# Moving the write of a row of softmax maxima from ScalarE to VectorE in a fused graph-and-experts kernel

## The chip, the cores and the metric

The kernel runs on one core of a Trainium2 chip. The metric is the time on the device in microseconds (us), here of that one core. The median of three runs of the kernel before is 1174.0 us, the lowest 1167.98 and the highest 1193.85.

## The reference

The input is 1250 rows of 512 numbers and 20000 edges. Two layers are computed, each with a layer norm ahead of it and a residual around it:

```python
# layer 1: mean over the edges, two products, batch norm, relu
h = aggr @ W_l.T + b_l + x @ W_r.T
x = x + relu(batch_norm(h) * gamma + beta)
# layer 2: each row goes to 2 of 4 experts; an expert is a transformer block
scores = einsum("htd,hsd->hts", q, k) / sqrt(D)        # 8 heads of 64
scores = where(mask, scores, -1e9)                      # keys of the other choice are hidden
a = softmax(scores, axis=-1)
o = einsum("hts,hsd->htd", a, v) @ opw.T + opb
x1 = xf + o;  out_e = x1 + gelu(ln(x1) @ w1.T + b1) @ w2.T + b2
```

What matters for the change is the softmax. For each query row its maximum over the keys has to be subtracted ahead of the exponential.

## The kernel before, in words

The graph layer and the routing of rows to experts fill the first third of the span. Then come four expert bodies, one after another. How many 128-row tiles an expert got is known only on the chip, so every engine's program holds five variants of a body (arms) and branches to the one that fits. An arm whose rows fit into 512 columns is a short body, the others are long. In this run one of the four bodies is long. It has 10 tiles (8 and 2, one group for each of the two choices) and 1280 columns, and it lies at about 640 to 1000 us of the span. Its columns are cut into three spans of 512, 512 and 256 (`spans`, `ns` = 3), and the attention of one head is `nx` = 18 steps: 16 with 512 queries and one tile of keys, 2 with 256 queries.

The engines run their own programs in order, and each waits on semaphores that the others raise. In one step g of a head in a long body:

- TensorE (`attend`, from line 1666) multiplies the probabilities of step g with the values (`high_sums`), those of step g-1 that are rounding remainders (`low_sums`), and makes the turned scores of step g+2 (`scores_t`, two matmuls, lines 1617 and 1619). Beside that it makes the plain scores of the next head (`scores`, line 1585), from which the maxima are taken, and half a piece of the next pair's projection (`project_beside`, line 1540).
- ScalarE (`exponentials`, from line 1092) makes the exponential twice from the bank of turned scores, once in 16 bits (`p_hi`, line 1078) and once in 32 bits (`p_all`, line 1081). At some steps it brings a projected piece out of its bank (`high_chunk`, lines 1051 and 1054).
- GpSimd takes the difference of the two (`p_lo`, line 790).
- VectorE (DVE; `attend`, from line 2462) takes the maxima of the plain scores of the next head (`maximum`, line 2420). It also normalises heads that are done (lines 2446 and 2447), makes the remainders of projected pieces (`low_chunk`, lines 2376 and 2379), and copies query and key halves into the operands of the next head: `head_high` (lines 2404 and 2405) and four parts of `head_rest` (line 2412).

The maximum is not subtracted by an instruction of its own. It is a row of the query operand: row `SHIFT` = 96 of `q_hi` holds the negated maximum (plus log 32), the same row of `k_hi` holds ones, and the matmul at line 1617 adds their product to the scores. To get there, VectorE writes the negated maxima as a column per tile (`neg_max`, line 2427). TensorE turns the columns into a row on one partition of a bank (`maxima_row`, line 1601; spans 0 and 1 at step `row_beside` = 13, span 2 at step 14), and an engine copies that row with the constant added into `q_hi`: this is `copy_maxima`, one instruction per span, on ScalarE at line 1066. It waits for `s_row` and raises `s_rowt`. TensorE waits for `s_rowt` ahead of the third span's turn (its bank is that of the first), and ahead of the turned scores of the next head.

The ScalarE program issues `copy_maxima` for spans 0 and 1 at step 14, behind that step's exponentials, and for span 2 at step 15. The first head's rows are copied ahead of the attention (line 1223), the other seven beside the head before them. Heads come in pairs: slot 0 and slot 1. Beside a head that prepares slot 1 the four `head_rest` copies stand at step 0 (`rest_steps`), and the projection of a later pair goes along, except for the last pair. Beside a head that prepares slot 0 the four copies stand at steps 5, 9, 14 and 14, with no projection. TensorE starts the next head's turned scores only when the fourth copy has been done (`s_qkc`, line 1612), and ScalarE waits for the same at the first projected piece (line 1114).

In short bodies the row is copied by a function of its own (`row_of`, line 1143).

## Time and profile before

| | |
|---|---|
| median of 3 runs | 1174.0 us |
| profiled execution | 1182.2 us, its span 1180.5 us |
| TensorE matmul busy | 963.5 us, 82% of the span |
| VectorE busy | 708.9 us, 60% |
| ScalarE busy | 514.6 us, 44% |
| GpSimd busy | 499.4 us, 42% |
| mean granted TensorE clock | 0.91 of full speed |

The span is the time from the first to the last instruction of the profiled execution. That execution's own time is 1.7 us more than its span, and it is 8.2 us above the median of the three runs. Busy shares are means over stages with different limits, so they don't say what a change in one stage is worth.

### The profile page before, as it was taken

To read this page: it belongs to the slowest core of one execution; us is meant where nothing else is said; L and a number is where in the kernel's file an instruction comes from. 1 tells how busy PE (TensorE), PEld (TensorE's weight loads), DVE (VectorE), ACT (ScalarE), POOL (GpSimd) and SP (SyncE) were. 2 spreads that over 40 slices of the span, in tenths; PEclk is the share of its full clock that TensorE was granted. 3 is DMA by queue.
4 is the path that set the end of the run, shared out by engine and by line. 5 is a ranking of instruction groups with operands and counts; after the bars stand their busy time and mean duration, and the time that the engine had idled before them with its cause. 6 is when DMAs were issued, how large, how long until landed. Compare 5 with 4: busy or idle time off the path is not lost.

```text
span 1180.5 us, 24797 instructions
## 1 busy us (share of the span) xinstructions
PE 963.5 (82%) x7212; PEld 566.1 (48%) x7213; DVE 708.9 (60%) x1659; ACT 514.6 (44%) x996; POOL 499.4 (42%) x455
## 2 busy tenths in 40 slices
PE   3898788999963877788778698898988889887775
PEld 2555565788822334334344344554545445433433
DVE  4597533544176677657667566565647448748743
ACT  2300211322162456345563535767768842436531
POOL 2101432454265853313442024666658752307531
PEclk9988898999985977899859799999999999999997
DMA  5492000000155631430105310000000042210011
GB/s 166 107 272 70 2 2 3 0 0 1 31 185 159 190 113 37 172 113 23 51 19 198 123 54 19 2 1 2 2 2 2 20 156 91 86 38 2 1 35 37
DMA packets 34883, 76.36 MB, mean 65 GB/s; under 512 B 8204, under 2 KB 8502, under 8 KB 34475
## 3 DMA queue, kind: packets, MB, share of 16 engines
q1 hardware_dynamic: 26122, 55.91, 15.3%
q0 software_dynamic: 8320, 16.49, 4.4%
q10 hardware_dynamic: 288, 2.10, 0.5%
q8 instruction: 76, 1.25, 0.4%
q14 instruction: 77, 0.62, 0.2%
HBM read 49.06 MB, written 26.70 MB: 64 GB/s over the span
## 4 chain that ended last, share of the span: by engine, by line
PE 60%; issue 12%; DVE 11%; ACT 8%; POOL 5%; DMA 1%; SPq 1%; ACTq 1%; DVEq 1%; POOLq 0%
PE bank L1499 14%; PE bank L1341 9%; PE bank L1381 6%; PE bank L1540 4%; PE bank L1728 4%; POOL p_lo L790 3%; PE bank L1375 2%; PE bank L1635 2%; PE bank L1303 2%; PE bank L1585 2%; ACT p_all L1081 2%; PE bank L1617 2%; DVE mx L2576 2%; PE bank L1619 1%; DVE mx L2420 1%
## 5 line engine op out<-in xcount | busy, mean ns | idle before, releaser
L790 POOL TENSOR_TENSOR p_lo<-p_all,p_hi 128x512 f16<-128x512 f32 (+2 forms) x240 | 257.1, 1088 | 222.0 <-ACT p_all L1081 221.1
L2105 DVE TENSOR_SCALAR oh_src<-iota,edge 125x1250 f16 x178 | 103.5, 582 | 101.8 <-PE bank L1341 99.3
L1078 ACT ACTIVATE p_hi<-bank 128x512 f16<-128x512 f32 (+2 forms) x240 | 132.3, 551 | 43.1 <-PE bank L1769 27.9
L1081 ACT ACTIVATE p_all<-bank 128x512 f32<-128x512 f32 (+2 forms) x240 | 131.8, 549 | 4.6 <-POOL p_lo L790 4.4
L2420 DVE TENSOR_REDUCE mx<-bank 128x1 f32<-128x512 f32 x144 | 89.5, 656 | 40.4 <-PE bank L1585 40.1
L1341 PE MATMUL bank<-oh_src,oh_dst 125*125 x534 | 110.5, 362 | 3.1 <-DVE oh_dst L2107 2.0
L1341 PEld LDWEIGHTS bank<-oh_src,oh_dst 125*125 x534 | 71.3, 145 | 42.1 <-issue 20.7
L1728 PE MATMUL bank<-hT,w 128*128 128x512 f16 x288 | 77.9, 407 | 16.4 <-DVE halves L2537 6.9
L1635 PE MATMUL bank<-v_hi,p_hi 128*128 128x65 f16 x832 | 68.4, 200 | 26.0 <-ACT p_hi L1078 24.5
L1635 PEld LDWEIGHTS bank<-v_hi,p_hi 128*128 128x128 f16 x832 | 50.3, 100 | 81.0 <-ACT p_hi L1078 52.0
L1635 PE MATMUL bank<-v_hi,p_lo 128*128 128x65 f16 x832 | 67.7, 199 | 17.8 <-POOL p_lo L790 15.3
L1499 PE MATMUL bank<-w,hT 128*128 128x512 f16 x264 | 64.5, 397 | 6.3 <-DVE hT L2341 6.3
L1649 PE MATMUL bank<-v_lo,p_hi 128*128 128x64 f16 x832 | 66.7, 198 | 0.0
L1540 PE MATMUL bank<-hT,w 128*128 128x512 f16 (+1 forms) x288 | 59.7, 350 | 3.6 <-DVE halves L2379 2.3
L1499 PE MATMUL bank<-w,oT 128*128 128x512 f16 x264 | 61.8, 384 | 0.0
L693 POOL TENSOR_TENSOR at_lo<-a_turn,at_hi 125x500 f32 (+1 forms) x30 | 29.5, 1014 | 68.2 <-ACT at_hi L907 68.2
L988 ACT ACTIVATE t<-bank,ep 128x256 f32<-128x256 f32 x44 | 21.3, 564 | 79.0 <-PE bank L1932 79.0
L1617 PE MATMUL bank<-q_hi,k_hi 97*128 97x512 f16 x144 | 54.6, 379 | 0.6
L1619 PE MATMUL bank<-q_both,k_both 128*128 128x512 f16 x144 | 54.5, 378 | 0.0
L2576 DVE TENSOR_REDUCE mx<-bank 128x1 f32<-128x128 f32 (+2 forms) x96 | 49.1, 551 | 8.0 <-PE bank L1742 7.4
L897 ACT COPY a_row<-bank 125x512 f32<-125x512 f32 (+1 forms) x30 | 13.4, 529 | 92.9 <-PE bank L1354 92.9
L1635 PEld LDWEIGHTS bank<-v_hi,p_lo 128*128 128x128 f16 x832 | 42.9, 101 | 22.8 <-POOL p_lo L790 22.6
(335 smaller groups left out, 2022.5 us busy)
## 6 DMA issues: line engine op xcount, KB each, us to landing
w_stage<-in_ew_dram SPq DMA_DIRECT2D x40, 512.0 KB, 5.0
lists<-zeros SPq DMA_DIRECT2D x1, 10340.0 KB
x_in<-lists SPq DMA_DIRECT2D x15, 517.0 KB, 7.5
x_mem<-lists SPq DMA_DIRECT2D x3, 1024.0 KB, 6.1
x_mem<-lists SPq DMA_DIRECT2D x1, 2560.0 KB, 10.6
out_dram<-x_mem SPq DMA_DIRECT2D x10, 250.0 KB
table<-rows SPq DMA_DIRECT2D x5, 449.8 KB
big<-in_x_dram SPq DMA_DIRECT2D x10, 224.0 KB
```

The costliest lines, as they stand in the source:

```text
L790: nc.gpsimd.tensor_tensor(p_lo[:, b % NPB, 0:cn], p_all[:, b % NP32, 0:cn], p_hi[:, b % NPB, 0:cn], ALU.subtract).then_inc(s_lo, 1)
L1078: nc.scalar.activation(p_hi[:, b % NPB, 0:cn], stb[b % 2][:, 0:cn], ACT.Exp).then_inc(s_exp, 1)
L1081: nc.scalar.activation(p_all[:, b % NP32, 0:cn], stb[b % 2][:, 0:cn], ACT.Exp).then_inc(s_all, 1)
L1341: last = nc.tensor.matmul(ab[k][0:TT, 0:cn], oh_dst[:, bass.ds(slot, 1), i, :], oh_src[:, bass.ds(slot, 1), i, c0:c0 + cn], start=False, s ...
L1499: last = nc.tensor.matmul(bank, lhs(a, c), rhs(b, c), start=(n == 0 and c == 0 and bias is None), stop=(n == 2 and c == chunks - 1))
L1540: last = nc.tensor.matmul(bank[:, 0:cn], w16[:, a, c * 3 * D + side * D + j * P:c * 3 * D + side * D + (j + 1) * P], hT[b][:, c, c0:c0 + c ...
L1617: nc.tensor.matmul(stb[g % 2][:, 0:cn], k_hi[0:SHIFT + 1, hd, kt * P:(kt + 1) * P], q_hi[0:SHIFT + 1, hd, c0:c0 + cn], start=True, stop=False)
L1635: last = nc.tensor.matmul(bank[:, t * HC:(t + 1) * HC], probs[:, t * P:(t + 1) * P], v_hi[:, kt, cols], start=first and t == 0, stop=True, ...
L1728: last = nc.tensor.matmul(pp[0][:, 0:nt * P], w16[:, a, c0:c0 + P], hT[b][:, c, 0:nt * P], start=k == 0, stop=k == 3 * KC - 1)
L2105: nc.vector.tensor_scalar(oh_src[:, bass.ds(slot, 1), i, 0:N].rearrange("p a n -> p (a n)"), iota[:, :], edge[:, 0, i, bass.ds(g, 1)], Non ...
L2420: nc.vector.tensor_reduce(mx[:, hd, t, s:s + 1], sbk[i % 2][:, 0:cn], AX.X, ALU.max).then_inc(s_mx, 1)
L2576: nc.vector.tensor_reduce(mx[:, hd, t1 + t, s:s + 1], sbk[i % 2][:, 0:cn], AX.X, ALU.max).then_inc(s_mx, 1)
```

## The change

In long bodies the copy of the row of maxima is taken out of ScalarE's program and put into VectorE's. ScalarE's activation with a bias becomes VectorE's `tensor_scalar` with an added constant. The operands and the semaphores stay the same, and so does everything on TensorE.

On VectorE spans 0 and 1 are copied at step 13, right behind the last maxima, and span 2 at step 14. Those `head_rest` copies that stand at step 14 (the third and the fourth, beside a head that prepares slot 0) now come behind the copy of span 2, where before they came ahead of it in the program. The first head's three copies come ahead of `owners`, `head_high(1)` and the four `head_rest(1)`. Short bodies keep their copy on ScalarE; only the tallies of the semaphore are carried on.

```diff
--- before.py
+++ after.py
@@ -1058,16 +1058,6 @@
                         projected.skip(2 * ns)
                         split.skip(2 * ns)
 
-                def copy_maxima(hd, part):
-
-                    for s in part:
-                        c0, cn = spans[s]
-                        act.wait_ge(s_row, rowed.at(s + 1))
-                        nc.scalar.activation(q_hi[SHIFT:SHIFT + 1, hd, c0:c0 + cn], sbk[s % 2][0:1, 0:cn],
-                                             ACT.Identity, bias=raised[0:1, 0:1]).then_inc(s_rowt, 1)
-                    if ns - 1 in part:
-                        rowed.skip(ns)
-
                 def exponential(x, x0):
 
                     s, c0, cn, kt, k, nk = shape.items[x % nx]
@@ -1100,10 +1090,6 @@
                     for g in range(n):
                         exponential(g, x0)
                         beside, i = heads[g // nx][1], g % nx
-                        if beside is not None and i == row_beside(nx) + 1:
-                            copy_maxima(beside, range(0, min(2, ns)))
-                        if beside is not None and i == row_beside(nx) + 2:
-                            copy_maxima(beside, range(2, ns)) if ns > 2 else None
                         for s, at in turns:
                             if at + 2 == g:
                                 high_heads(j, s, turned_bank(s))
@@ -1220,7 +1206,6 @@
                         copy_value(t)
                     high_weights(e, NWP - 1)
                     valued.skip(nt)
-                    copy_maxima(0, range(ns))
                     act.wait_ge(s_given, e + 1)
                     exponentials([(0, 1)], 0, None, (), 1)
                     act.wait_ge(s_scat, 16 * 2 * NT)
@@ -1228,6 +1213,7 @@
                         exponentials([(1, 0), (0, 1)], nx, j, (), j + 2)
                     exponentials([(1, 0), (0, 1)], nx, H // 2 - 2)
                     exponentials([(1, None)], nx, H // 2 - 1, range(QKV_P))
+                    rowed.skip(H * ns)
 
                 nc.scalar.activation(unread[:, :], ident[32:64, 0:1], ACT.Gelu, scale=1.0)
                 act.wait_ge(s_sT, scored.at(0))
@@ -2304,6 +2290,7 @@
             dve.sem_inc(s_hsplit, 2)
             nc.vector.tensor_copy(ep_ln1[:, :].unsqueeze(1), epar[:, 0:1, L1W:BQ]).then_inc(s_ln1, 1)
             seconds = Tally(dve, "dve_seconds", 0)
+            rowed = Tally(dve, "dve_rowed", 0)
             steps = Tally(dve, "dve_steps", 0)
             scored = Tally(dve, "dve_scored", 0)
             maxed = Tally(dve, "dve_maxed", 2)
@@ -2323,7 +2310,7 @@
             gelued = Tally(dve, "dve_gelued", 0)
             mixed = Tally(dve, "dve_m2", 0)
             parts = Tally(dve, "dve_parts", 0)
-            counts = [heads, seconds, steps, scored, maxed, scored_t, summed, exact, high_o, normal_o, affine, attn, x1_done, normed,
+            counts = [heads, seconds, rowed, steps, scored, maxed, scored_t, summed, exact, high_o, normal_o, affine, attn, x1_done, normed,
                       turned, gelued, mixed, parts, sides]
 
             def step(ins):
@@ -2366,6 +2353,16 @@
             def expert_dve(e, shape):
                 spans, nt, nx, np = shape.spans, shape.nt, shape.nx, shape.np
                 ns, nq = len(spans), len(shape.queries)
+                def copy_maxima(hd, part):
+
+                    for s in part:
+                        c0, cn = spans[s]
+                        dve.wait_ge(s_row, rowed.at(s + 1))
+                        nc.vector.tensor_scalar(q_hi[SHIFT:SHIFT + 1, hd, c0:c0 + cn], sbk[s % 2][0:1, 0:cn],
+                                                math.log(RAISE), None, ALU.add).then_inc(s_rowt, 1)
+                    if ns - 1 in part:
+                        rowed.skip(ns)
+
                 def low_chunk(k, pair, bank):
 
                     side, (c0, cn) = k % 2, spans[k // 2]
@@ -2474,17 +2471,24 @@
                         (hd, beside), i = parts[g // nx], g % nx
                         if g == nx:
                             scored_t.skip(nx)
-                        if beside is not None and (before or g >= nx):
-                            if i == 0:
-                                head_high(beside)
-                            for part, at in enumerate(rest_steps(nx, beside)):
-                                if i == at:
-                                    head_rest(beside, part)
+                        copies = beside is not None and (before or g >= nx)
+                        if copies and i == 0:
+                            head_high(beside)
+                        for part, at in enumerate(rest_steps(nx, beside)):
+                            if copies and at == i and at <= row_beside(nx):
+                                head_rest(beside, part)
                         if before and g == 1:
                             normalise_heads(0, nq - 1, 0)
                         if beside is not None:
                             for k in scores_beside(nx, i):
                                 maximum(beside, k)
+                            if i == row_beside(nx):
+                                copy_maxima(beside, range(0, min(2, ns)))
+                            if i == row_beside(nx) + 1 and ns > 2:
+                                copy_maxima(beside, range(2, ns))
+                        for part, at in enumerate(rest_steps(nx, beside)):
+                            if copies and at == i and at > row_beside(nx):
+                                head_rest(beside, part)
                         for s, at in turns:
                             if at + 3 == g:
                                 low_of(s)
@@ -2654,6 +2658,7 @@
                     high_o.skip(H // 2 - 1 + nq)
                     heads.skip(H // 2 - 1 + nq)
                     seconds.skip(H // 2)
+                    rowed.skip(H)
                 else:
                     for p in range(AHEAD // 2, np):
                         for q in range(2):
@@ -2667,6 +2672,7 @@
                         for i in range((t - 1) * nx // (nt - 1), t * nx // (nt - 1)):
                             maximum(0, i)
                     exact.skip(nt)
+                    copy_maxima(0, range(ns))
                     owners(e, nt)
                     head_high(1)
                     for part in range(4):
```

## Rows read from the trace of the kernel before

**Rows 1.** The page: busy time, share of the span and count, by engine.

```profile
PE 963.5 (82%) x7212; PEld 566.1 (48%) x7213; DVE 708.9 (60%) x1659; ACT 514.6 (44%) x996; POOL 499.4 (42%) x455
```

**Rows 2.** The page: the chain that ended last, shares of the span by engine.

```profile
PE 60%; issue 12%; DVE 11%; ACT 8%; POOL 5%; DMA 1%; SPq 1%; ACTq 1%; DVEq 1%; POOLq 0%
```

**Rows 3.** Groups by line and form, ACT: count, busy us, mean ns, idle before, releaser.

```profile
L1066 ACT ACTIVATE q_hi<-bank,spot 1x512 f16<-1x512 f32 x16 | 10.0, 669 | 6.8 <-PE bank L1601 6.5
L1066 ACT ACTIVATE q_hi<-bank,spot 1x256 f16<-1x256 f32 x8 | 3.7, 461 | 0.2
```

**Rows 4.** Timeline beside slot 1: start, us, engine, line, op, tiles, idle before, releaser.

```profile
746.18 0.82 PE L1540 MATMUL bank<-hT,w 128*128 128x256 f16 x6
...
747.35 1.25 ACT L1066 ACTIVATE q_hi<-bank,spot 1x512 f16<-1x512 f32 x2 [1.68 <-PE bank L1601]
...
748.16 0.27 PE L1601 MATMUL bank<-ident_h,neg_max 128*1 128x128 f16 x2
748.62 0.47 ACT L1051 ACTIVATE halves<-bank,ep 128x256 f16<-128x256 f32 x1
...
749.35 0.60 ACT L1078 ACTIVATE p_hi<-bank 128x512 f16<-128x512 f32 x1
749.49 0.42 DVE L2376 TENSOR_TENSOR halves<-t,halves 128x256 f16<-128x256 f32 x1 [4.24 <-ACT t L1054]
...
750.00 0.30 PE L1635 MATMUL bank<-v_hi,p_hi 128*128 128x65 f16 x4 [1.57 <-ACT p_hi L1078]
...
750.61 2.47 POOL L790 TENSOR_TENSOR p_lo<-p_all,p_hi 128x512 f16<-128x512 f32 x3 [3.35 <-ACT p_all L1081]
```

**Rows 5.** Timeline beside slot 1 of the last pair, without projection.

```profile
924.87 0.60 ACT L1078 ACTIVATE p_hi<-bank 128x512 f16<-128x512 f32 x1
...
926.13 2.47 POOL L790 TENSOR_TENSOR p_lo<-p_all,p_hi 128x512 f16<-128x512 f32 x3 [1.44 <-ACT p_all L1081]
```

**Rows 6.** Timeline beside slot 0.

```profile
772.39 0.50 DVE L2412 COPY q_both<-halves 64x1280 f16<-64x1280 f16 x1
...
772.81 0.48 DVE L2412 COPY k_both<-halves 64x1280 f16<-64x1280 f16 x1
772.83 1.25 ACT L1066 ACTIVATE q_hi<-bank,spot 1x512 f16<-1x512 f32 x2
772.90 1.40 POOL L790 TENSOR_TENSOR p_lo<-p_all,p_hi 128x512 f16<-128x512 f32 x1 [0.36 <-ACT p_all L1081]
...
774.75 0.30 PE L1635 MATMUL bank<-v_hi,p_hi 128*128 128x65 f16 x4 [0.84 <-ACT p_hi L1078]
...
775.37 2.47 POOL L790 TENSOR_TENSOR p_lo<-p_all,p_hi 128x512 f16<-128x512 f32 x3 [1.06 <-ACT p_all L1081]
...
776.93 0.39 PE L1617 MATMUL bank<-q_hi,k_hi 97*128 97x512 f16 x1
```

**Rows 7.** Timeline of the first head's start.

```profile
713.82 1.60 ACT L1066 ACTIVATE q_hi<-bank,spot 1x512 f16<-1x512 f32 x3 [1.19 <-PE bank L1601]
...
714.78 0.16 DVE L2351 COPY place_share<-x_in 128x10 f32<-128x10 f32 x1
...
715.61 0.49 DVE L2404 COPY q_hi<-halves 64x1280 f16<-64x1280 f16 x1
...
716.83 4.22 POOL L790 TENSOR_TENSOR p_lo<-p_all,p_hi 128x512 f16<-128x512 f32 x3 [2.00 <-ACT p_all L1081]
...
717.33 1.35 DVE L2412 COPY q_both<-halves 64x1280 f16<-64x1280 f16 x1
...
718.60 1.45 DVE L2412 COPY k_both<-halves 64x1280 f16<-64x1280 f16 x1
...
720.83 0.69 ACT L1051 ACTIVATE halves<-bank,ep 128x512 f16<-128x512 f32 x1 [1.87 <-PE bank L1540]
```

**Rows 8.** Groups by line and form, DVE.

```profile
L2420 DVE TENSOR_REDUCE mx<-bank 128x1 f32<-128x512 f32 x128 | 83.5, 686 | 39.3 <-PE bank L1585 39.0
```

**Rows 9.** Groups by line and form, GpSimd.

```profile
L790 POOL TENSOR_TENSOR p_lo<-p_all,p_hi 128x512 f16<-128x512 f32 x160 | 190.8, 1213 | 130.2 <-ACT p_all L1081 129.5
```

**Rows 10.** One line of the code: duration min/median/max, first and last start, forms.

```profile
L2564 DVE CAST bias_rows<-o_rows x8: 406/416/3443, 410.0 to 1065.7; 1x512 f16<-1x512 f32 x8
```

## The prediction

> **What bounds the kernel now.** I read the page first. TensorE is busy for 963.5 us of the span against ScalarE's 514.6 [rows 1], and it holds 60% of the chain that ended last, with ScalarE at 8% and DMA at 1% [rows 2]. So no engine is full, and ScalarE in particular has time to spare; what a move off ScalarE can bring is only what other engines wait for because ScalarE's program is in order. DMA's 1% also says that no later transfer is likely to take a gain back. Next come the groups by form: the copy of the row stands there with 16 pieces of 512 (669 ns) and 8 of 256 (461 ns), 24 in all, three for each of 8 heads, and they are the long body's alone [rows 3]. Their busy time is 10.0 + 3.7 = 13.7 us, so 1.2% of the span is a ceiling for the busy time itself. Then I read the timeline around the copies, since eight events of a few us can only be judged one by one. They fall into three kinds: four beside a head that prepares slot 1, three beside one that prepares slot 0, and the first, which comes ahead of the attention. All of one kind look alike to within some 0.3 us, so one of each is shown.
>
> **Kind 1, beside slot 1 (four times).** The reader should see in [rows 4] that ScalarE stands idle for 1.68 us until TensorE's turned row is there at 747.35, though the projected piece that it has to fetch next was done at 746.18 + 0.82 = 747.0. The two copies take 1.25, the piece (748.62) and the exponential (749.35) come behind, and TensorE waits 1.57 us for that exponential, until 750.00. GpSimd is idle for 3.35 us at the same place, so it is not what would be late next. With the copies gone, ScalarE takes the piece at about 747.1 instead of 748.62, and everything behind it moves by 1.5: the exponential starts at 747.9 and TensorE can go on at 748.6, just behind its own third turn (748.16 + 0.27 = 748.43). That is 1.4 us earlier than 750.00. The copy of span 2 stood on ScalarE between this step's exponentials and the next ones (0.46 us), and goes as well, but TensorE has its own 0.8 us of projection and turned scores there, so I count nothing more. Cover on VectorE: it is idle for 4.24 us before 749.49, its next work being the remainder of that same piece. Copies of 0.69 put into it from 747.35 end at 748.65, the third (0.42) runs from 748.65 to 749.07, and the remainder starts behind it, 0.4 us earlier than now. Nobody waits for the remainder before the next even piece, three steps on. The last pair has no piece to fetch, but the same queue: the exponential at 924.87 could start when its scores are done, some 1.5 us earlier, and GpSimd's idle 1.44 us behind it shows that the probabilities were late there too [rows 5]. I take 1.4 for it as well. Sum: 4 x 1.4 = **5.6 us gained**.
>
> **Kind 2, beside slot 0 (three times).** In [rows 6] ScalarE doesn't wait ahead of its copies, but TensorE waits 0.84 us for the exponential behind them at 774.75. By the exponentials alone the turned scores of the next head (now at 776.93) could start 1.0 us earlier: `p_lo` follows `p_lo` at about 1.2 us [rows 9] from 772.90, so the second is there at 775.3 or, without the two copies in the first one's 1.40, at 775.2, and two groups of sums put the scores at 775.9. But they also need the fourth `head_rest` copy, and this is what the change moves. Today the third and fourth run at 772.39 and 772.81, at 0.50 and 0.48, while GpSimd is idle before 772.90. Afterwards VectorE does the copies first: 772.83 to 774.1, and the third, after TensorE's turn for it, until 774.5. By then GpSimd is in its next `p_lo`. What a `head_rest` copy costs beside `p_lo` can be read at the start of the body: 1.35 and 1.45 us with GpSimd at work from 716.83, against 0.49 for the same size before it began [rows 7]; the starts show that each has waited for the end of a GpSimd instruction of about 1.2 us [rows 9]. So the third runs until about 775.6 and the fourth until 776.7 to 776.8: the turned scores start at 776.8 instead of 776.93. The cover for the two copies, GpSimd's idle stretch, is gone, and the copy gate `s_qkc` becomes what ends last. Sum: 3 x 0.1 = **0.3 us gained**, with 1.0 each if the copies slip in between GpSimd's instructions and -2.2 each if both wait for two of them.
>
> The Trainium skill (SBUF — State Buffer, section on the shared port pair) says that a VectorE copy in a two-port mode and a GpSimd instruction exclude each other: whoever starts first keeps the pair for its whole instruction. This trace agrees with its 0.49 against 1.35 and 1.45, and the rule speaks against the change, since it moves two such copies from a quiet stretch into a busy one. The same page says that an instruction with one input outside these modes does not contend, which would leave the moved row copy itself, with its source in a bank, free of it.
>
> **Kind 3, the first head (once).** The three copies now stand ahead of `owners`, `head_high(1)` and four `head_rest(1)`. They end at 713.8 + 0.64 + 0.64 + 0.42 = 715.5; `owners` takes 0.8 from there (714.78 to 715.61 today), so `head_high` starts at 716.4 instead of 715.61 [rows 7]. Five of the six copies then lie beside GpSimd's `p_lo` (from 716.83) instead of two. Each of them waits for one GpSimd instruction until GpSimd has made the three that ScalarE has given it, at about 721.6; then the last two end at 722.1 and 722.5, where the fourth ended at 720.05. ScalarE's first projected piece waits for it and starts at 720.83 today, with the exponentials of the next steps queued behind. So it slips by 1.7 us, and TensorE with it: **1.7 us lost** (0 if the copies are not held, 2.9 if the last two are held once more). ScalarE's own three copies ahead of the first exponential go, but the first turned scores wait for the first copy in either kernel, so nothing comes of it.
>
> **The unknown price.** VectorE has no such instruction today: one partition, 512 numbers of 32 bits out of a bank, 16 bits out. The nearest row by source and length is the maximum over 512 out of a bank, 0.686 us [rows 8]; the nearest by shape is a cast of 1x512 out of SBUF, 0.416 [rows 10]. The source decides in my view, so I take 0.69, 0.64 from start to start. Between the two ends the copies finish up to 0.5 us sooner, which could pass on to kinds 2 and 3 only, at most 4 x 0.5 = 2.0. Against ScalarE's 0.669 [rows 3] the price is the same. VectorE gets about 16 x 0.69 + 8 x 0.42 = 14.4 us of work on 708.9. The Trainium skill (VectorE: DVE Perf Modes, section on the TRN2 errata) gives 120 cycles plus one per element from a bank for VectorE at 0.96 GHz and 172 plus one at 1.2 GHz for ScalarE, an estimate by that page of 0.66 against 0.57 us: by it each copy would be 0.09 dearer where it moves, a disadvantage for the change, but under 0.2 us for a pair.
>
> **The sum.** -5.6 - 0.3 + 1.7 = **-4.2 us**. The profiled execution would go from 1182.2 to 1178.0. It lies 8.2 above the median of the runs shown; the difference applies to the median as well, since the long body is in every run: 1174.0 - 4.2 = **1169.8 us**, 0.36% less. About 2% is what a measurement of this kernel can tell from no change, so this is a "same".
>
> **Rivals.**
> - *Slower: the fourth `head_rest` copy holds up each slot 0.* Its place is the wait for `s_qkc` ahead of the turned scores. If the two copies wait for two `p_lo` each, they end 2 x 1.2 later than in my sum, at 779.1, and three heads lose 2.2 each, and the first head 2.9: 6.6 + 2.9 - 5.6 = +3.9, 1177.9 us. It decides as soon as the fourth copy ends later than 776.9 of the old scale by more than 1.3 us. For it: one such wait each is already seen. Against it: GpSimd has only three `p_lo` there (2.47 us) and runs dry. Chance 0.18.
> - *Full gain.* If VectorE's copies are not held, kind 2 gives 3 x 1.0 and kind 3 loses nothing: -8.6, 1165.4 us. For it: the same copies take 0.5 in other places while GpSimd is in a chain of `p_lo`. Chance 0.17.
> - *Nothing.* The exponentials come earlier but `p_lo` or VectorE's maxima take the time back within the head, so the copies were never on the path: 0, 1174.0 us. For it: ScalarE is only 8% of the chain. Against it: TensorE's 1.57 us wait is for ScalarE by name, with GpSimd and VectorE both idle. Chance 0.20.
> - My forecast, between -6 and -2: 0.45.
>
> **Range.** The cases reach from -8.6 to +3.9. Their ends, with the middle of the distribution of single medians: the three runs lie 6.0 below and 19.9 above their median, and I allow some 4 us for that on either side. 1174.0 - 8.6 - 4 = 1161, 1174.0 + 3.9 + 4 = 1182. No case reaches 2% (23 us) in either direction by itself: the ceiling of gain is 13.7, and a loss of 23 would need three times what the slower rival gives. I leave 0.02 for each side for the spread of runs.
>
> **What would show it.** The row copy appears on VectorE with 24 pieces, near 0.69 and 0.42. TensorE's wait of 1.57 ahead of line 1635 shrinks to about 0.2 beside slot 1. Beside slot 0 the third and fourth `head_rest` copies show 1.1 or more each, and the turned scores are released by them and not by ScalarE. At the start the first piece of the projection is released by a VectorE copy and comes about 1.7 us later. The stretch from the first exponential to the last of the long body shrinks by 4. It would be wrong if `head_rest` stays at 0.5 in its new place, if VectorE's copy is well off 0.69, or if the maxima of the next head come later than today.

## The result, and the profile after

The changed kernel ran at a median of 1164.69 us (17 runs, 1159.20 to 1172.41) beside 1174.96 for the kernel before (17 runs). The ratio is 0.9921, with a 95% interval of 0.9894 to 0.9948: 9.3 us less, 6.1 to 12.5 by the interval. The ratio compares fast runs alone, while the median of the kernel before includes some over 1.5% above its fastest. The forecast was 4.2 less, 1169.8 us, in a range of 1161 to 1182; the measured time lies inside that range. The profiled execution took 1159.2 us against 1182.2 before. Most of those 23 us are not the change's, as the stages below show.

The page of the changed kernel, busy time by engine and the chain that ended last by engine:

```profile
PE 950.7 (82%) x7212; PEld 558.4 (48%) x7213; DVE 724.4 (63%) x1683; ACT 501.2 (43%) x972; POOL 501.5 (43%) x455
...
PE 58%; DVE 13%; issue 12%; ACT 8%; POOL 5%; DMA 1%; DVEq 1%; SPq 1%; ACTq 1%; POOLq 0%
```

Against [rows 1] ScalarE has 24 instructions fewer and 13.4 us less work, VectorE 24 more and 15.5 more. VectorE's share of the chain went from 11% to 13% [rows 2], ScalarE's stayed at 8%. The moved copy itself, and the `head_rest` copies that share VectorE with it, in the groups by line and form (count, busy us, mean ns, idle before them):

```profile
L2409 DVE COPY k_both<-halves 64x1280 f16<-64x1280 f16 x14 | 12.0, 859 | 0.0
L2409 DVE COPY q_both<-halves 64x1280 f16<-64x1280 f16 x14 | 12.0, 857 | 0.1
...
L2361 DVE TENSOR_SCALAR q_hi<-bank 1x512 f16<-1x512 f32 x16 | 10.3, 678 | 7.7 <-PE bank L1587 7.7
...
L2361 DVE TENSOR_SCALAR q_hi<-bank 1x256 f16<-1x256 f32 x8 | 3.3, 406 | 0.0
```

The price is 0.678 and 0.406 us, where 0.69 and 0.42 had been taken. The `head_rest` copies got dearer, from 758 and 738 ns before to 859 and 857.

Next the windows: the stretch up to the long body's attention, the attention, and what follows it (duration; busy time and count of TensorE, its weight loads, VectorE, ScalarE and GpSimd; granted clock, DMA share, GB/s). Before:

```profile
0.00:713.10 713.10, 569.76 (x3609) 352.07 (x3610) 423.72 (x1110) 246.28 (x482) 252.68 (x236) 0.88 0.28 87
713.10:951.50 238.40, 206.29 (x2359) 117.56 (x2360) 144.16 (x267) 180.22 (x352) 162.67 (x142) 0.99 0.02 6
951.50:1180.50 229.00, 187.42 (x1246) 96.47 (x1245) 140.98 (x283) 88.13 (x164) 84.02 (x78) 0.93 0.17 58
```

After:

```profile
0.00:701.60 701.60, 565.46 (x3609) 347.94 (x3610) 424.86 (x1111) 246.25 (x482) 254.36 (x236) 0.89 0.29 88
701.60:934.70 233.10, 204.80 (x2359) 117.99 (x2360) 158.87 (x291) 166.95 (x328) 163.17 (x142) 0.99 0.02 6
934.70:1157.50 222.80, 180.44 (x1245) 92.46 (x1245) 140.66 (x283) 87.99 (x164) 83.95 (x78) 0.96 0.17 59
```

Only the middle stretch holds changed instructions: it lost **5.3 us**. The first lost 11.5 and the last 6.2 with the same instruction counts in both kernels; over the traces of all the kernels below, the first stretch took between 701.6 and 722.5 us and the last between 221 and 229, whichever engine made the copies. So one profiled pair says nothing finer than some 20 us about the whole, and what follows reads the change inside the attention.

**The yardstick** is one interval per head: from the start of its `neg_max` reduction (the last step ahead of the row) to the start of the turned scores of the head it prepares; for the first head, to ScalarE's first projected piece. In the three kinds of the prediction:

| kernel | first head | kind 1 (slot 1), four times | kind 2 (slot 0), three times |
|---|---|---|---|
| before | 7.71 | 7.22, 7.15, 7.15, 4.96 | 4.81, 4.80, 5.00 |
| after | 8.86 | 5.88, 5.82, 5.81, 3.48 | 4.48, 4.49, 4.49 |
| difference | +1.15 | -1.34, -1.33, -1.34, -1.48 | -0.33, -0.31, -0.51 |

In the kernels below an interval whose code is the same mostly repeats to some 0.05 us, so a term of 0.3 can be read. With the copies on ScalarE a few values stand apart by 0.2 to 0.45: 7.35, 7.38 and 7.60 where others show 7.15, and 5.00 where others show 4.80. The sum is -5.5 + 1.15 - 1.15 = -5.5 us, against 5.3 in the window. The third head of kind 2 is such a case before: 5.00, where two kernels below with the same code there show 4.80 and one 5.00, so that kind is worth 1.0 to 1.15.

What lies between the intervals took 189.6 us before and 189.8 after, but over all the traces below without added work on VectorE it took 187.7 to 191.1. TensorE's granted clock differed as well: over the attention it was 0.99 in both traces of the pair, 1.00 in the kernel with ScalarE's work put back, where that rest was the shortest, and 0.96 in the kernel with nothing on VectorE, where it was the longest. So the length of the whole attention is good to about 3 us only, and the intervals are the finer measure.

**Kind 1 after**, in the timeline (start, us, engine, line, operation, idle before, releaser):

```profile
734.60 0.23 DVE L2424 TENSOR_REDUCE neg_max<-mx 128x8 f16<-128x16 f32 x2
...
736.70 0.47 ACT L1051 ACTIVATE halves<-bank,ep 128x256 f16<-128x256 f32 x1 [1.45 <-PE bank L1526]
736.93 1.61 DVE L2361 TENSOR_SCALAR q_hi<-bank 1x512 f16<-1x512 f32 x3 [2.10 <-PE bank L1587]
...
737.42 0.60 ACT L1068 ACTIVATE p_hi<-bank 128x512 f16<-128x512 f32 x1
...
738.07 0.18 PEld L1621 LDWEIGHTS bank<-v_hi,p_hi 128*128 128x128 f16 x4 [0.25 <-ACT p_hi L1068]
...
738.57 0.42 DVE L2373 TENSOR_TENSOR halves<-t,halves 128x256 f16<-128x256 f32 x1
...
738.69 2.59 POOL L790 TENSOR_TENSOR p_lo<-p_all,p_hi 128x512 f16<-128x512 f32 x3 [1.85 <-ACT p_all L1071]
...
740.49 0.39 PE L1603 MATMUL bank<-q_hi,k_hi 97*128 97x512 f16 x1
```

ScalarE now takes the projected piece as soon as TensorE has made it (1.45 us of idle, released by L1526, where [rows 4] had the turned row L1601), the exponential follows, and the wait for it ahead of the sums is 0.25 us at their weight load instead of 1.57. VectorE's copies lie in what was its 4.24 us of idle time, and the remainder (L2373) starts behind them.

**Kind 2 after:**

```profile
760.36 0.23 DVE L2424 TENSOR_REDUCE neg_max<-mx 128x8 f16<-128x16 f32 x2
...
761.07 1.61 DVE L2361 TENSOR_SCALAR q_hi<-bank 1x512 f16<-1x512 f32 x3 [0.48 <-PE bank L1587]
761.13 4.01 POOL L790 TENSOR_TENSOR p_lo<-p_all,p_hi 128x512 f16<-128x512 f32 x4 [0.35 <-ACT p_all L1071]
...
762.71 1.03 DVE L2409 COPY q_both<-halves 64x1280 f16<-64x1280 f16 x1
...
763.67 0.95 DVE L2409 COPY k_both<-halves 64x1280 f16<-64x1280 f16 x1
...
764.84 0.39 PE L1603 MATMUL bank<-q_hi,k_hi 97*128 97x512 f16 x1 [1.09 <-DVE k_both L2409]
```

The two copies that took 0.50 and 0.48 in [rows 6] stand behind the row copy, inside GpSimd's four `p_lo`, and take 1.03 and 0.95. They end at 764.62, and the turned scores start at 764.84. The view of one line of the code gives the bill: who waited for L2409.

```profile
  PE bank L1603: 3.3, 3
  ACT halves L1051: 3.0, 1
```

Three waits of TensorE, 1.1 us each (kind 2), and one of ScalarE (the first head). **The first head after:**

```profile
701.56 0.23 DVE L2424 TENSOR_REDUCE neg_max<-mx 128x8 f16<-128x16 f32 x2
702.27 1.61 DVE L2361 TENSOR_SCALAR q_hi<-bank 1x512 f16<-1x512 f32 x3 [0.48 <-PE bank L1587]
...
704.83 0.49 DVE L2401 COPY q_hi<-halves 64x1280 f16<-64x1280 f16 x1
...
705.24 0.48 DVE L2402 COPY k_hi<-halves 64x1280 f16<-64x1280 f16 x1
705.28 4.19 POOL L790 TENSOR_TENSOR p_lo<-p_all,p_hi 128x512 f16<-128x512 f32 x3 [2.00 <-ACT p_all L1071]
...
705.64 1.45 DVE L2409 COPY q_both<-halves 64x1280 f16<-64x1280 f16 x1
...
707.01 1.44 DVE L2409 COPY k_both<-halves 64x1280 f16<-64x1280 f16 x1
...
708.47 1.35 DVE L2409 COPY q_both<-halves 64x1280 f16<-64x1280 f16 x1
...
709.75 0.48 DVE L2409 COPY k_both<-halves 64x1280 f16<-64x1280 f16 x1
...
710.42 0.69 ACT L1051 ACTIVATE halves<-bank,ep 128x512 f16<-128x512 f32 x1 [3.05 <-DVE k_both L2409]
```

`head_high` starts 3.27 us behind `neg_max`, 0.78 later than before; three `head_rest` copies are held (1.45, 1.44, 1.35) instead of two, and ScalarE's piece waits for the fourth.

### The profile page after: what moved, and what is told of

Its sections match the earlier page's. It is cut to its first block, busy times and chain, and to the rows that moved or that the text cites. A ratio compares the mean times of both kernels' runs of the same rounds, so it can differ in the third digit from the quotient of the medians.

```text
span 1157.5 us, 24801 instructions
## 1 busy us (share of the span) xinstructions
PE 950.7 (82%) x7212; PEld 558.4 (48%) x7213; DVE 724.4 (63%) x1683; ACT 501.2 (43%) x972; POOL 501.5 (43%) x455
## 4 chain that ended last, share of the span: by engine, by line
PE 58%; DVE 13%; issue 12%; ACT 8%; POOL 5%; DMA 1%; DVEq 1%; SPq 1%; ACTq 1%; POOLq 0%
PE bank L1485 14%; PE bank L1327 9%; PE bank L1367 6%; PE bank L1526 4%; PE bank L1714 4%; POOL p_lo L790 3%; PE bank L1361 2%; PE bank L1621 2%; PE bank L1289 2%; DVE mx L2580 2%; PE bank L1571 2%; DVE mx L2417 2%; PE bank L1603 1%; ACT p_all L1071 1%; PE bank L1605 1%
## 5 line engine op out<-in xcount | busy, mean ns | idle before, releaser
L1526 PE MATMUL bank<-hT,w 128*128 128x512 f16 (+1 forms) x288 | 60.6, 354 | 3.6 <-DVE halves L2376 2.3
L1714 PEld LDWEIGHTS bank<-hT,w 128*128 128x128 f16 x288 | 27.9, 103 | 52.1 <-issue 10.3
```

The costliest lines, as they stand in the source:

```text
L1526: last = nc.tensor.matmul(bank[:, 0:cn], w16[:, a, c * 3 * D + side * D + j * P:c * 3 * D + side * D + (j + 1) * P], hT[b][:, c, c0:c0 + c ...
L1714: last = nc.tensor.matmul(pp[0][:, 0:nt * P], w16[:, a, c0:c0 + P], hT[b][:, c, 0:nt * P], start=k == 0, stop=k == 3 * KC - 1)
```

## The experiments

All start from the changed kernel. One constant picks the events that VectorE copies; for the others the old ScalarE function is called at its old places, and the semaphore counts are kept in step (shortened):

```
+ON_DVE = ("first", 0, 1)       # the first head, beside slot 0, beside slot 1
 # ScalarE, attention step
+if beside is not None and beside not in ON_DVE:
+    if i == row_beside(nx) + 1:
+        copy_maxima(beside, range(0, min(2, ns)))
+    if i == row_beside(nx) + 2:
+        copy_maxima(beside, range(2, ns)) if ns > 2 else None
 # VectorE, attention step
+if beside in ON_DVE:
     if i == row_beside(nx):
         copy_maxima(beside, range(0, min(2, ns)))
```

Theory: the three kinds are independent terms, each set by what ends last in its own stretch. Rivals: the gain of one kind comes from another, or the time is saved as ScalarE's work and not as a wait. A kernel with one run only has a time that says nothing of so small an effect, since the runs of the kernel before lie up to 26 us apart; such kernels are read by their intervals.

**One kind alone, three kernels.** Beside slot 1 alone, `ON_DVE = (1,)`:

> VectorE copies the row only beside the four heads that prepare slot 1 (kind 1); the other twelve copies stay on ScalarE as before. Measure: from the start of neg_max to the start of the next head's first turned scores (kind 1: 7.22 us before, 5.89 after; kind 2: 4.81 and 4.48), and at the first head from neg_max to the first projected piece on ScalarE (7.71 before, 8.86 after). My theory, that each kind has a limit of its own and they add up: 5.9 in kind 1, 4.8 in kind 2, 7.7 at the first head, so the whole gain of kind 1 (4 x 1.35 = 5.4 us) without the loss. Rival, that heads pass the time on or take it back (an early head meets a late one): kind 1 well above 5.9, or kind 2 above 4.8.

Beside slot 0 alone, `ON_DVE = (0,)`:

> VectorE copies the row only beside the three heads that prepare slot 0 (kind 2). My theory: kind 2 at 4.5 us with the turned scores released by VectorE's fourth head_rest copy, kind 1 at 7.2 with TensorE's wait of 1.57 back, first head at 7.7. The whole is worth 3 x 0.33 = 1.0 us. Rival, that the load of ScalarE counts and not the order of its program: kind 2 at 4.8 - 1.7 = 3.1, since ScalarE loses three copies of 1.7 us in all.

The first head alone, `ON_DVE = ("first",)`:

> VectorE copies only the first head's three spans, ahead of owners, head_high and head_rest. My theory: the first projected piece on ScalarE is released by VectorE's fourth head_rest copy and comes 8.9 us after neg_max (7.7 before), with three or more of the six head copies at 1.3 to 1.5 us beside GpSimd; kinds 1 and 2 stay at 7.2 and 4.8. A loss of 1.15 us. Rival, that this shift is of other origin (for example the clock or the weights): 7.7.

Measured, with the granted clock level in the first head's interval:

| kernel | first head (clock) | kind 1 | kind 2 |
|---|---|---|---|
| slot 1 alone | 9.77 (1.2 GHz) | 5.88, 5.82, 5.81, 3.48 | 4.81, 4.79, 4.80 |
| slot 0 alone | 10.23 (1.2 GHz) | 7.22, 7.15, 7.38, 4.96 | 4.48, 4.48, 4.48 |
| first alone | 10.08 (1.2 GHz) | 7.22, 7.15, 7.60, 4.84 | 4.81, 4.80, 4.80 |

Their single runs took 1180.7, 1172.0 and 1176.3 us beside 1174.7 for the kernel before. Kinds 1 and 2 are at their new values exactly where the copy is on VectorE. Elsewhere they are at their old ones, but for the 7.38 and 7.60 named above and 4.84 for 4.96. The terms are independent, and none of kind 1's gain is passed on. The rival of the second kernel, 3.1 in kind 2 for ScalarE's load, fell with 4.48. The expectations for the first head (7.7, 7.7 and 8.9) were all missed: TensorE was granted 1.2 GHz there, and the interval was about 10 with the copy on either engine. What that means is told below.

**ScalarE's work put back, without its wait.** Is kind 1's gain the 1.25 us of work that left ScalarE, or is it that this work had to wait for the turned row? Three activations of the same sizes go back to the old places, from a constant into a row that nobody reads, so they wait for nothing of TensorE's:

```
+for c0, cn in (spans[0:2] if i == row_beside(nx) + 1 else spans[2:ns]):
+    act.wait_ge(s_dum, dum.at(0))
+    nc.scalar.activation(t32[0:1, 1, 0:cn]..., four, ACT.Identity, bias=raised[0:1, 0:1]).then_inc(s_dum, 1)
```

Not shown are the condition on the step and the definition of `four`, a view of a constant.

> The changed kernel, with work put back on ScalarE at the old places: beside each of the seven heads three activations of the old lengths (512, 512, 256 numbers on one partition, from a constant in SBUF into a row that nobody reads), which wait for nothing but one another. My theory, that the gain of kind 1 is ScalarE's wait for the turned row with other work behind it: the two of 512 fall into ScalarE's idle 1.45 us, and kind 1 stays within 0.5 us of 5.89 (the third, 0.5 us, stands between exponentials that TensorE waits for). In kind 2 ScalarE had no wait, so TensorE waits for the exponential again as before (0.8 us), and the turned scores come at 4.8. Rival, that ScalarE's busy time is what counts: kind 1 back at 7.2.

Kind 1 stayed at 5.89, 5.82, 5.81, its fourth head was 4.62, and kind 2 became 4.66, 4.90, 4.66. The timeline of the first of kind 1:

```profile
747.66 0.23 DVE L2455 TENSOR_REDUCE neg_max<-mx 128x8 f16<-128x16 f32 x2
...
748.20 1.46 ACT L1119 ACTIVATE t<-ident,spot 1x512 f32<-1x512 f32 x2
...
749.75 0.47 ACT L1055 ACTIVATE halves<-bank,ep 128x256 f16<-128x256 f32 x1
```

The 1.46 us of work fit wholly into the 1.45 us in which ScalarE waits for the projection, and the piece starts 2.09 us behind `neg_max`, as after the change (2.10). So beside slot 1, where a piece is projected, this work by itself costs nothing, and the 1.3 us came from **the wait for the turned row at the head of ScalarE's queue**: it let the copies begin only at 747.35 [rows 4], when the piece was already there (747.0), so that they stood in front of it. Whether a wait with no work behind it would cost anything was not run; by those rows it would be some 0.3 us. Not so in the fourth head: it has no piece, and of its 1.48 gained 1.14 are lost again. There the work itself counts, as it does in part in kind 2 (0.2 to 0.4 of it). The attention as a whole, 232.9 us against 233.1, does not show this loss of 1.9 us in the intervals: it is the trace with the clock at 1.00 throughout and the short rest of 187.7.

**The `head_rest` copies ahead of the row copy.** If the gate of kind 2 is the pair of copies beside GpSimd, then putting them before `p_lo` starts should free the turned scores:

```
-[row // 3 + 1, 2 * row // 3 + 1, row + 1, row + 1]
+[row // 3 + 1, 2 * row // 3 + 1, row, row]
```

> The changed kernel, with the third and fourth head_rest copies beside slot 0 put at step 13, ahead of the row copies, where GpSimd is idle or at its last remainder. My theory, that the copy gate takes back 1 us of kind 2: the two at about 0.5 us each, the row copies 0.4 later, the turned scores 3.5 us after neg_max instead of 4.48, released by GpSimd's remainders, so 3 x 1.0 = 3 us faster than the changed kernel (ratio to before about 0.992). Rival, that the later row copies hold up TensorE's turn of the third span and with it as much: 4.3 or more.

Kind 2 fell to 3.71, 3.70, 3.70, by 0.78 each, and the rest stayed. Its timeline:

```profile
763.40 0.23 DVE L2445 TENSOR_REDUCE neg_max<-mx 128x8 f16<-128x16 f32 x2
...
763.66 0.50 DVE L2430 COPY q_both<-halves 64x1280 f16<-64x1280 f16 x1
...
764.09 0.48 DVE L2430 COPY k_both<-halves 64x1280 f16<-64x1280 f16 x1
764.17 3.79 POOL L791 TENSOR_TENSOR p_lo<-p_all,p_hi 128x512 f16<-128x512 f32 x4 [0.36 <-ACT p_all L1082]
...
764.60 1.61 DVE L2382 TENSOR_SCALAR q_hi<-bank 1x512 f16<-1x512 f32 x3
...
766.75 0.30 PE L1642 MATMUL bank<-v_hi,p_lo 128*128 128x65 f16 x4 [0.33 <-POOL p_lo L791]
767.11 0.39 PE L1624 MATMUL bank<-q_hi,k_hi 97*128 97x512 f16 x1
```

The same copies take 0.50 and 0.48, the second because it began 0.08 us ahead of GpSimd. The row copy starts 0.49 us later behind `neg_max` (1.20 against 0.71) and still takes 1.61 beside the whole chain of `p_lo`: with one input, out of a bank, it isn't held. The Trainium skill (SBUF — State Buffer, section "Who interferes with whom") states both: whoever issues first gets the shared pair for its whole instruction, and a VectorE instruction with at most one input in SBUF and outside the two-port modes does not contend. These rows agree, with 0.50 and 0.48 against 1.03 and 0.95 for the copies and 1.61 either way for the rows. What ends last now is GpSimd's remainder, and with it 1.1 us of 4.81 are gained in all, the 1.0 that the prediction gave to exponentials without the gate.

The same order with the first head's copies left on ScalarE, `ON_DVE = (0, 1)`:

> As e4, and the first head's three copies back on ScalarE. If the terms add up: kind 1 at 5.9, kind 2 at 3.5, the first head at 7.7, which is 5.4 + 3 x 1.3 = 9.3 us off the kernel before (ratio about 0.992, with the uncertainty of this measurement of 0.3%), and 4.2 less than the changed kernel. If they don't, the later heads are held by GpSimd's remainders and the ratio is 0.995.

Intervals: first 10.36 (1.2 GHz, so not the 7.7 expected), kind 1 5.89, 5.81, 5.80, 3.48, kind 2 3.71, 3.70, 3.70. In time, beside the kernel before (median 1174.22 over 29 runs):

| kernel | median, us (12 runs) | ratio, 95% interval |
|---|---|---|
| changed kernel again | 1164.97 | 0.9939 [0.9906, 0.9972] |
| rest copies first | 1165.55 | 0.9941 [0.9911, 0.9971] |
| rest copies first, first head on ScalarE | 1161.80 | 0.9927 [0.9892, 0.9962] |

> The changed kernel once more. The long body gave 5.4 us in the traces (4 x 1.35 + 3 x 0.33 + ... - 1.15, with a clock alike in both), the medians 10.3. My theory, that the rest is the spread of runs outside the long body, where both programs are the same: 0.995 of the kernel before. Rival, that the change also gives something outside the long body: 0.991 again.

The advantage in the trace of the second and the third over the changed kernel, 2.3 us (3 x 0.78), is finer than these intervals. The third is the lowest by its median and the second is not, so neither is faster than the changed kernel as far as the runs show. The repeat of the changed kernel, 0.9939, lies between the expected 0.995 and its rival, 0.991, and its interval excludes neither.

**More work ahead of each row copy.** Each gets one further copy of the same bank ahead of it, into a row that nobody reads:

```
+for again in range(1):
+    step(nc.vector.tensor_scalar(t32[0:1, 1, 0:cn], sbk[s % 2][0:1, 0:cn], math.log(RAISE), None, ALU.add))
 nc.vector.tensor_scalar(q_hi[SHIFT:SHIFT + 1, hd, c0:c0 + cn], ...
```

> The changed kernel with each row copy made twice on VectorE, the first time into a row that nobody reads, and waited for. My theory, that VectorE has room for the copies in kind 1 but only for about their own length: each copy costs some 0.75 more, the third span's turn on TensorE comes 0.75 us later and the next step with it, and the remainder of the projected piece 2.0 later. Kind 1 at 5.9 + 0.7 = 6.6; in kind 2 the fourth head_rest copy comes 2.0 later and the turned scores at 6.5; the first head at 8.86 + 1.5. Rival, that VectorE's idle 4.2 us hide any of it: kind 1 at 5.9.

Kind 2 rose by 1.23, to 5.71, 5.72, 5.72; kind 1 did not rise (5.72, 5.64, 5.64, 3.48), so the expected 6.6 was a miss and the rival was right. There TensorE's third turn waited 0.57 us for VectorE, but GpSimd's remainder still ended last. The first head came to 10.99 at 1.2 GHz, where ScalarE's piece waited for the fourth `head_rest` copy. For kind 2 the expected 6.5 was too much, and the timeline says why:

```profile
775.94 0.67 POOL L791 TENSOR_TENSOR p_lo<-p_all,p_hi 128x256 f16<-128x256 f32 x1 [0.41 <-ACT p_all L1082]
776.32 0.63 DVE L2433 COPY q_both<-halves 64x1280 f16<-64x1280 f16 x1
776.88 0.48 DVE L2433 COPY k_both<-halves 64x1280 f16<-64x1280 f16 x1
...
777.58 0.60 PE L1624 MATMUL bank<-q_hi,k_hi 97*128 97x512 f16 x1 [2.32 <-DVE k_both L2433]
```

The row copies end 2.11 us later, but GpSimd runs dry meanwhile, and the two copies take 1.11 together instead of 1.98. So here a later pair was held less and not more, which speaks against the "slower" rival. With three further copies instead of one (`range(3)`):

> The changed kernel with each row copy made four times on VectorE, three times into a row that nobody reads. Doubled copies cost kind 1 nothing (5.64 to 5.72 us against 5.81 to 5.88), although TensorE's third turn came 0.6 later, which I read as cover by GpSimd's remainders: TensorE waits for them at the end of the head anyway. That cover is under 1 us. With four copies the turn comes 2.1 us later than in the changed kernel and the bank copy of span 2 as much again: kind 1 at 6.6 or more, kind 2 at 8.1 (4.48, doubled 5.72, and 1.2 more for each repeat). Rival, that kind 1 isn't held by VectorE at any of these lengths: 5.7.

Kind 1 came to 6.91, 7.34, 6.89 and 5.57, the first three as expected (6.6 or more). Kind 2 came to 9.32, three times, where 8.1 had been expected: it is 3.60 above the kernel with one further copy, 1.8 per repeat, since the two `head_rest` copies already ran nearly free there and had nothing left to give back. TensorE's third turn waited 2.00 us for the row copy beside slot 0. So VectorE's slack beside slot 1 holds one repeat (1.8 us) free of charge and not three; two were not tried.

**Nothing on VectorE,** `ON_DVE = ()`, and the changed kernel a third time beside it (the kernel before: 1177.47 over 23 runs):

> Control: the changed kernel's code with all 24 row copies given back to ScalarE at their old places, VectorE's program as before but for the place of two copies among instructions of the same step. The heads should come at 7.2, 4.8 and 7.7 us again (10.1 at the first head where the clock is at its lower level there). My theory, that the traces' 5.4 to 6.6 us in the long body are the whole of the change: 1.000 of the kernel before, within 0.3%. Rival, that part of the gap between the medians comes from the layout of the code or from the pool of executions, and not from the copies: 0.997.

> The changed kernel beside that control, in the same job. With the first head's loss hidden in most executions (the traces so far have TensorE's clock at 1.2 GHz there in 8 of 10, and then TensorE's projection releases ScalarE at 10.1 us whether VectorE is late or not): 4 x 1.36 + 3 x 0.33 = 6.4 us, 0.9945 of the kernel before. Rival, a steady gain beyond the long body: 0.992 or less.

The first was at 1176.61, 0.9991 [0.9956, 1.0026], with kind 1 at 7.18, 7.35, 7.14, 4.96 and kind 2 at 4.81, 4.80, 5.00: undoing the copies brings the old intervals back, and the time as far as this interval tells (its rival, 0.997, lies inside it too). The first head was at 9.77, at 1.2 GHz. The second was at 1169.00, 0.9938 [0.9903, 0.9973], with 8.86, then 5.85, 5.81, 5.81, 3.48 and 4.49, 4.49, 4.49; neither the expected 0.9945 nor the rival's 0.992 is excluded.

**The first head's clock.** Of the 13 traces four had TensorE at 2.4 GHz in that interval (before, after, after a third time, and ScalarE's work put back) and nine at 1.2. Two windows, in the changed kernel's second trace the 6.8 us from the end of the turned row on, and, below it, in its first trace the whole from `neg_max` to the first piece (the clock is the third column from the right, as a share of 2.4 GHz):

```profile
705.40:712.20 6.80, 6.35 (x29) 2.52 (x30) 6.65 (x15) 3.15 (x6) 4.36 (x4) 0.51 0.26 80
```

```profile
701.60:710.40 8.80, 7.57 (x66) 3.71 (x66) 8.14 (x18) 3.15 (x6) 5.88 (x4) 1.00 0.19 61
```

And the second trace's timeline at the end of that interval:

```profile
704.69 0.61 PE L1587 MATMUL bank<-ident_h,neg_max 128*1 128x128 f16 x8 [2.11 <-DVE neg_max L2424]
...
709.28 2.77 PE L1526 MATMUL bank<-hT,w 128*128 128x512 f16 x6
...
711.62 1.45 DVE L2409 COPY k_both<-halves 64x1280 f16<-64x1280 f16 x1
...
712.90 1.46 PE L1526 MATMUL bank<-hT,w 128*128 128x512 f16 x6
...
714.48 0.69 ACT L1051 ACTIVATE halves<-bank,ep 128x512 f16<-128x512 f32 x1 [3.79 <-PE bank L1526]
```

Six matmuls of the projection take 2.77 us at 1.2 GHz and 1.46 once the clock is back. The fourth `head_rest` copy is done at 713.07, and ScalarE's piece waits for TensorE until 714.48: the copies are off the path. At the low clock the interval was 9.77, 9.77, 10.23, 10.36 with ScalarE's copies there and 10.07, 10.08, 9.68 with VectorE's (without the two kernels of added work), so **the loss of kind 3 shows at the full clock alone**: 8.86 in three traces with VectorE's copies against 7.71 in the only one with ScalarE's. With added work the copies do end last at the low clock as well (10.99 and 13.05). TensorE had stood idle for 2.11 us ahead of that stretch in all 13 traces alike; why the clock fell in nine and not in four, the traces don't show.

## Why the prediction was right and wrong, point by point

- **The price** (0.69 and 0.42): right, 0.678 and 0.406. The row with the same source, a bank, was the right guide; the row with the same shape, 0.416 for 1x512 out of SBUF, would have been far off. ScalarE's 0.669 [rows 3] is the same price. The estimate by the Trainium skill (VectorE: DVE Perf Modes, section on the TRN2 errata), 0.66 against 0.57, met VectorE's within 0.02 and was 0.10 under ScalarE's measured time, so its 0.09 of disadvantage did not appear.
- **Kind 1** (-5.6): right, -5.5, and by the path named: the wait ahead of the sums shrank to 0.25, the remainder starts behind the third copy. The last pair, argued from the same queue and GpSimd's idle time, gave 1.48 for 1.4, but its size was partly luck. The prediction gave it the mechanism of the three others, and the experiment with ScalarE's work put back told them apart: in the last pair most of the saved time (1.14 of 1.48) is the work itself, in the three others the wait ahead of it.
- **Kind 2** (-0.3): the gate was right (the fourth `head_rest` copy releases the turned scores, by name), its size was not. "The third runs until about 775.6 and the fourth until 776.7 to 776.8" is the term that missed. The third copy started and ended within 0.1 us of that (3.38 behind `neg_max`, 775.5 on the old scale), but the fourth was held for less: it took 0.95 and not 1.1 to 1.2, and ended at 776.4. In these traces a copy's time depends on where in a `p_lo` it begins. The gain was 0.31 to 0.51 each, 1.0 to 1.15 in all.
- **Kind 3** (+1.7): mis-sized, +1.15 at the full clock. The start was right (`head_high` 0.78 us later, 0.8 by the prediction). "Five of the six copies then lie beside GpSimd's `p_lo`" failed: `head_high(1)`'s second copy began at 705.24, 0.04 us ahead of GpSimd, and ran free, and the last found GpSimd dry again, so three were held. The fourth `head_rest` copy ended 1.74 us later than before and not 2.45. And the step left out TensorE's clock. At 1.2 GHz the projection ends later than the copies and the loss is none; that was the case in the nine traces of 13 at that clock, but for the two kernels of added work.
- **The sum** (-4.2): the attention stretch lost 5.3 between the profiled pair, both at the full clock in the first head, and 7.0 between the kernel with nothing on VectorE (242.07) and the changed one's second trace (235.08), both at the low clock there. The two mis-sized terms erred in the same direction, towards too little gain, by 0.7 to 0.85 and by 0.55, so nothing cancelled.
- **The time** (1169.8 against 1164.7): 9.3 us by the ratio, and 5.3 to 7.0 by the stretch that the change touches, in two pairs of traces with a like clock in the first head. Over all traces of these kernels that stretch took 240.2 us in the mean of two with the copies on ScalarE and 234.0 in the mean of three of the changed kernel, 6.2 less. The measured 9.3 lies outside the prediction's own case of 2 to 6 us gained, to which it gave the chance of 0.45; the intervals' 5.5 lies inside it. The two repeats, 0.9939 and 0.9938, give 7.2 and 7.3, which fits; 7.0 of 1175 would be 0.9940, inside all three intervals, and 5.3 (0.9955) inside the repeats' alone. The 2 to 4 us by which the first result exceeds the stretch **stay open**. The stages outside the attention hold the same instructions and scatter by some 20 us, so chance is likely, but it isn't shown.
- **The rivals.** "Nothing" (0) and "slower" (+3.9) fell. That a loss of 23 us would need three times the slower rival holds for its 9.5 us of losses (3 x 9.5 - 5.6 = 22.9) and not for its +3.9. "Full gain" named a number (1165.4) that the median all but meets, but this is luck, as its mechanism didn't happen: VectorE's copies were held, three times in the first head and twice in each kind 2. The experiment with the copies put first shows the full gain of kind 2 when they are not.

## What to carry to other kernels

Look for an instruction that waits for a distant producer at the head of an in-order queue while the next one's input is ready: what moving it brings is at most the time from when that next input is ready to when the waiting instruction ends, here 747.0 to 748.6 [rows 4], of which 1.34 us came through. Its busy time alone says neither that it costs anything nor how much. Then look at the engine that takes it over: where it now stands ahead of copies that GpSimd's instructions hold up, put those first, before GpSimd's chain starts. And measure such a change in the intervals of the stretch it touches, since one pair of profiles differed by 23 us here of which 5.3 were its own.

## What the runs showed of the hardware

- Whether a 64x1280 copy is held by GpSimd hung on a few hundredths of a microsecond: begun 0.04 or 0.08 us ahead of a `p_lo` it took 0.48, begun inside one 0.63 to 1.45.
- The granted clock of TensorE in the first 7 to 9 us of the attention was 0.51 in one trace and 1.00 in another of the very same kernel, and the start of the first projected piece moved by 1.2 us with it (8.86 and 10.07). At the full clock the copy's engine mattered there, at half it didn't.
- A copy of 1x512 out of a bank costs the same on both engines (0.678 and 0.669 us), while a cast of the same length in SBUF took VectorE 0.416 in the median [rows 10].
